# A fused feed-forward, state-space and feed-forward layer on one core: last scan group joined with the next layer's start, ranks by exclusive or, one weight split on another engine

**Trace summary.** How to read it: one execution, slowest core, us unless ns; L and a number is a source line. 1 busy time by engine, 2 the same in 40 slices (tenths; PEclk the granted TensorE clock), 3 DMA queues, 4 the chain that set the end, 5 groups by cost and what they waited for, 6 DMA issues and landing times.

```text
span 688.5 us, 11429 instructions
## 1 busy us (share of the span) xinstructions
PE 632.9 (92%) x3756; PEld 530.4 (77%) x3756; DVE 511.7 (74%) x1430; ACT 319.6 (46%) x577; POOL 306.8 (45%) x240
## 2 busy tenths in 40 slices
PE   0998899999997998999999999986988999999997
PEld 0777788988986976677686776845877889889887
DVE  3999877779896439687786877869799586586652
ACT  3653523524534436665466655653554435335322
POOL 1488674556624444333433344340153643644542
PEclk9999999999998999999999999999999999999999
DMA  9200200000000000000000000000000000000000
GB/s 337 90 2 1 69 2 1 1 1 1 1 0 1 1 1 0 1 1 2 0 0 0 0 0 0 0 1 0 1 1 1 0 31 0 30 0 0 30 1 31
DMA packets 6968, 11.12 MB, mean 16 GB/s; under 512 B 1040, under 2 KB 5904, under 8 KB 6544
## 3 DMA queue, kind: packets, MB, share of 16 engines
q1 hardware_dynamic: 6928, 10.63, 4.4%
HBM read 8.53 MB, written 2.10 MB: 15 GB/s over the span
## 4 chain that ended last, share of the span: by engine, by line
PE 59%; DVE 27%; issue 8%; ACT 2%; POOL 1%; SPq 1%; DVEq 0%; POOLq 0%; ACTq 0%
PE bank L1440 38%; PE bank L1585 16%; DVE work L813 5%; PE bank L1446 4%; DVE x L885 2%; DVE work L492 1%; DVE equal L586 1%; DVE work L610 1%; DVE work L855 1%; DVE equal L594 1%; DVE workr L720 1%; DVE work L598 1%; DVE work L588 1%; DVE equal L583 1%; DVE stats L503 1%
## 5 line engine op out<-in xcount | busy, mean ns | idle before, releaser
L1300 POOL TENSOR_TENSOR workr<-work,workr 128x512 fp32r<-128x512 f32 x64 | 102.3, 1599 | 163.4 <-ACT workr L995 163.3
L1585 PEld LDWEIGHTS bank<-wd,workr 128*128 128x128 f32 x768 | 102.6, 195 | 5.0
L1585 PE MATMUL bank<-wd,workr 128*128 128x256 f32 x768 | 104.6, 287 | 0.0
L1440 PE MATMUL bank<-workr,wg 128*128 128x512 f32 (+1 forms) x384 | 101.0, 398 | 1.1 <-DVE work L610 0.8
L1440 PE MATMUL bank<-workr,wu 128*128 128x512 f32 (+1 forms) x384 | 98.3, 391 | 0.0
L995 ACT ACTIVATE workr<-work 128x512 fp32r<-128x512 f32 x64 | 40.4, 630 | 105.1 <-PE bank L1585 61.5
L1446 PE MATMUL bank<-cst,work 128*128 128x128 f32 (+1 forms) x368 | 57.6, 281 | 32.2 <-DVE work L492 18.4
L1440 PEld LDWEIGHTS bank<-workr,wu 128*128 128x128 f32 x384 | 72.8, 190 | 15.6
L610 DVE SCALAR_TENSOR_TENSOR work<-work,bank 128x512 f32<-128x512 f32 x64 | 43.7, 683 | 52.0 <-PE bank L1440 23.1
L1446 PEld LDWEIGHTS bank<-cst,work 128*128 128x128 f32 (+1 forms) x368 | 43.2, 146 | 47.9 <-issue 30.6
L1440 PEld LDWEIGHTS bank<-workr,wg 128*128 128x128 f32 x384 | 69.1, 191 | 13.3 <-DVE work L610 1.2
(11 more groups left out here) (151 smaller groups left out, 1145.8 us busy)
## 6 DMA issues: line engine op xcount, KB each, us to landing
x<-in_u SPq DMA_DIRECT2D x4, 512.0 KB, 6.6
out<-x SPq DMA_DIRECT2D x3, 512.0 KB, 3.0
work<-in_wg SPq DMA_DIRECT2D x1, 1024.0 KB, 5.6
staged<-in_wu SPq DMA_DIRECT2D x1, 1024.0 KB, 7.7
staged<-in_wd SPq DMA_DIRECT2D x1, 1024.0 KB, 12.5
work<-in_win SPq DMA_DIRECT2D x1, 640.0 KB, 3.6
work<-in_de SPq DMA_DIRECT2D x1, 512.0 KB, 11.0
work<-in_ue SPq DMA_DIRECT2D x1, 512.0 KB, 11.7
```

The costliest lines, as they stand in the source:

```text
L1300: gp.tensor_tensor(gus[:, LO, n % 2, :], gu[:, n % 2, :], gus[:, HI, n % 2, :].bitcast(fp32), ALU.subtract)\
L1440: last = nc.tensor.matmul(out, lhsT, rhs, start=n == 0, stop=n == len(pairs) - 1)
L1585: last = nc.tensor.matmul(o, lhsT, rhs, start=u % NU == 0 and m == 0 and g % 2 == 0, stop=u == NU - 1 and m == 2, skip_group_check=True)
```

**Timings so far.**

- median of 3 runs: 689.25 us
- profiled execution, its own time: 690.26 us
- span in its trace: 688.5 us
- TensorE matmul (PE) busy: 632.9 us, 92%
- VectorE (DVE) busy: 511.7 us, 74%
- ScalarE (ACT) busy: 319.6 us, 46%
- GpSimd (POOL) busy: 306.8 us, 45%
- mean granted clock of TensorE: 0.987
- chain that ended last: PE 59%, DVE 27%, issue 8%

**Reference program.**

```python
x = u                                             # (1, 2048, 256)
x = x + 0.5 * ffn(layernorm(x))
x = x + attn(layernorm(x))
x = x + 0.5 * ffn(layernorm(x))

def ffn(h):                                       # inter 1024, 512 experts, 64 keys a side, top 8
    q = (h @ W_q).reshape(2, n, 64)
    s = einsum('tnd,tdk->tnk', q, keys)           # two lists of 64 key scores
    (sx, sy), (ix, iy) = top_k(s, 8)
    scores, pk = top_k((sx[:, :, None] + sy[:, None, :]).reshape(n, 64), 8)
    indices = (ix * 64 + iy) of the 8 best pairs  # clipped at 511 by the gather
    ew = silu(h . down_embed[indices]) * softmax(scores)
    return silu(h @ gate_w) * (h @ up_w) @ down_w + ew @ up_embed[indices]

def attn(h):                                      # d_inner 512, 8 heads of 64, state 64
    z, xBC, dt = split(h @ W_in.T)
    xBC = silu(causal_conv4(xBC))
    y = ssd_scan(x * dt, A * dt, B, C) + D * x
    return rmsnorm(y * silu(z)) * norm_w @ W_out.T
```

**Modification.** Three things are changed.

- The last scan group has its own functions (`last_group`) on VectorE, ScalarE and TensorE. Normalization, transposes, queries and the first products of layer 2's first two blocks stand between its steps; the inverse root for the first 12 tiles is worked out with that of the group before (`joint`), and that of the last four tiles later (`factors("rest")`). GpSimd leaves out the last state update, which nothing reads. The banks of layer 2's first transposes and queries are others.
- In routing, the comparison, multiplication and sum that gave a rank become an exclusive or on integers and a minimum; a table of codes is prepared once, and one small operation per block makes the code of each pick.
- The low half of the gate weight `wz` is subtracted by VectorE, two units later than GpSimd did it.

In the scan's first group one copy by ScalarE also stands earlier.

```diff
-SPLITS_A = [("win", win, "p"), ("wdt", wdt, "p"), ("wz", wz, "p")]
+SPLITS_A = [("win", win, "p"), ("wdt", wdt, "p"), ("wz", wz, "v")]
-NBANK = (6, 2, 6, 6)
-QBANK = (4, 5, 6, 6)
+NBANK = ((6, 2, 6, 6), (0, 0, 6, 6))
+QBANK = ((4, 5, 6, 6), (5, 7, 6, 6))
 # VectorE, routing
                 elif part == 3:
                     ch.wait()
+                    ch.do(v.scalar_tensor_tensor(pickcode[:, :, :], ixyf[:, 1, :, :], float(TOPK),
+                                                 first8[:, :].unsqueeze(1).to_broadcast([P, GT, TOPK]), ALU.mult, ALU.add))
...
-                    ch.do(v.tensor_scalar(least[:, :, :], least[:, :, :], -1.0, float(TOPK), ALU.mult, ALU.add))
+                    ch.do(v.tensor_scalar(limit[:, :, :], limit[:, :, :], CODE, None, ALU.add))
...
-                    ch.do(v.tensor_tensor(eq, iota[:, :].unsqueeze(1).unsqueeze(3).to_broadcast([P, 2, NKEY, TOPK]),
-                                          ixyf[:, 1, g:g + 2, :].unsqueeze(2).to_broadcast([P, 2, NKEY, TOPK]), ALU.is_equal))
-                    ch.wait()
-                    ch.do(v.tensor_tensor(eq, eq, rankw[:, :].unsqueeze(1).unsqueeze(1).to_broadcast([P, 2, NKEY, TOPK]), ALU.mult))
-                    ch.wait()
-                    ch.do(v.tensor_reduce(ranky[:, g:g + 2, :], eq, AX.X, ALU.add))
+                    ch.do(v.tensor_tensor(eq.bitcast(i32), iota[:, :].bitcast(i32).unsqueeze(1).unsqueeze(3).to_broadcast([P, 2, NKEY, TOPK]),
+                                          pickcode[:, g:g + 2, :].unsqueeze(2).to_broadcast([P, 2, NKEY, TOPK]), ALU.bitwise_xor))
+                    ch.wait()
+                    ch.do(v.tensor_reduce(firsty[:, g:g + 2, :], eq, AX.X, ALU.min))
...
 # VectorE, front_late
                 elif u == START + 2:
                     conv(0, 0, 3, None, True)
+                    split_lo(dve, v, "v", SPLITS_A[2:], len(SPLITS) + 2)
 # GpSimd, front_late
-                if u == START:
-                    split_lo_halves(pool, gp, "p", SPLITS_A[2:], len(SPLITS) + 2)
-                elif u == START + 3:
+                if u == START + 3:
 # VectorE, the last group
+            def last_group(b, q):
+                k, S1 = b * AG + 1, ffn_s[1]
+                dve.wait_ge(S["ss"], nth(b * AG))
+                first = Steps(joint, FACTOR, 1 - q)
+                ch.wait()
+                while first.n < FACTOR // 2:
+                    first()
+                scan_in(k)
+                while first.n < FACTOR:
+                    first()
+                ch.wait()
+                dve.wait_ge(S["xc"], nth(GROUPS * (CONVC + 1)))
+                dve.wait_ge(S["ydps"], nth(b * AG))
+                normalized(NORDER[0] * GT, xn[:, 0, :, :], GT, S1["xn"])
+                from_before(k, b, q, 0)
+                weights_of(k, 0)
+                scan_in(k + 1)
+                state_of(k)
+                normalized(NORDER[1] * GT, xn[:, 1, :, :], GT, S1["xn"])
+                transposed_lo(1, 0)
+                residual(b - 1, None, varc[:, 0, TILES + FIRST:TILES + FIRST + AG])
+                weights_of(k + 1, 1)
+                gated(k, q, 0)
+                transposed_lo(1, 1)
+                from_before(k + 1, b, q, 1)
+                gated(k + 1, q, 1)
+                dve.wait_ge(S1["hps"], nth(KD))
+                normalized(NORDER[2] * GT, xn[:, 0, :, :], GT, S1["xn"])
+                dve.wait_ge(S["ss"], nth(TILES))
+                norm = Steps(variance, RSQRT + 1, q)
...
+                step(0, 0, S1)
+                residual(b)
+                step(1, 0, S1)
+                factors("rest")
+                dve.wait_ge(S1["hps"], nth(2 * KD))
+                normalized(NORDER[3] * GT, xn[:, 1, :, :], GT, S1["xn"])
 # VectorE, ffn(1): routing(0, S, 0) and transposed_lo(1, 2) change places
 # TensorE, the last group
+            def last_group(b, q):
+                k, S1 = b * AG + 1, ffn_s[1]
+                tokens(k, b, q, 0)
+                pe.wait_ge(S["decays"], nth(b + 1))
+                output(k - 1)
+                from_before(k, q, 0)
+                tokens(k + 1, b, q, 1)
+                to_after(k)
+                pe.wait_ge(S["conv"], nth(GROUPS * CONVC))
+                first_rows(1, 0)
+                decay_sums(k + 1, 1)
+                within(k, q, 0)
+                pe.wait_ge(S1["hl"], nth(KD))
+                first_rows(1, 1)
+                from_before(k + 1, q, 1)
+                gated_t(k, 0)
+                pe.wait_ge(S["lx"], nth(2 * TILES))
+                first_query(1, 0)
+                within(k + 1, q, 1)
+                output(k)
+                pe.wait_ge(S["bt"], nth(TILES))
+                first_query(1, 1)
+                products(0, 0, S1, True)
+                gated_t(k + 1, 1)
+                output(k + 1)
```

More of the change, by code:

```diff
@@ L130, in program @@
         best = part("ffn", GT, TOPK)
+        pickcode = best.bitcast(i32)
         rest = part("ffn", GT, 64)
@@ L148, in program @@
         eqx = part("ffn", GT, XKEYS, TOPK)
-        least = part("ffn", GT, XKEYS)
+        limit = part("ffn", GT, XKEYS)
         exn = part("ffn", GT, XKEYS)
-        ranky = part("ffn", GT, NKEY)
+        firsty = part("ffn", GT, NKEY)
         W = part("ffn", GT, NEXP)
@@ L451, in _ @@
             TSETS = {"even": [0, 1, 2, 3, 8, 9, 10, 11], "odd": [4, 5, 6, 7, 12, 13, 14, 15],
-                     "most": list(range(8)), "last": list(range(8, 16))}
+                     "most": list(range(8)), "last": list(range(8, 16)), "rest": list(range(12, 16))}
             def pick(t, tset):
@@ L706, in sizes2, with start, transposed_lo @@
                 sizes0()
[L708 to L713, removed]
+            def start():
+                first_sums(0)
+                first_sums(1)
+                factors("even")
                 for n in (0, 1):
-                    normalized(NORDER[n] * GT, xn[:, n, :, :], GT, ffn_s[L]["xn"], between)
-            def transposed_lo(S, n):
+                    normalized(NORDER[n] * GT, xn[:, n, :, :], GT, ffn_s[0]["xn"])
+            def transposed_lo(L, n):
+                S = ffn_s[L]
                 for k in range(KD):
                     dve.wait_ge(S["h"], nth(n * KD + k + 1))
-                    v.tensor_tensor(hT[:, NORDER[n], LO, k, :], bank[NBANK[n] + k][:, :],
+                    v.tensor_tensor(hT[:, NORDER[n], LO, k, :], bank[NBANK[L][n] + k][:, :],
                                     hT[:, NORDER[n], HI, k, :].bitcast(fp32), ALU.subtract).then_inc(S["hl"], 1)
@@ L732, in ffn @@
                 if L == 0:
-                    start(0)
+                    start()
                     split_lo(dve, v, "v", SPLITS[:1], 0)
                     constants()
-                transposed_lo(S, 0)
-                transposed_lo(S, 1)
-                if L == 0:
+                    transposed_lo(L, 0)
+                    transposed_lo(L, 1)
                     for n in (2, 3):
                         first_sums(n)
[L741 to L748, removed]
+                    factors("odd")
+                    step(0, 0, S)
+                    dve.wait_ge(S["hps"], nth(KD))
+                    normalized(NORDER[2] * GT, xn[:, 0, :, :], GT, S["xn"])
+                    step(1, 0, S)
+                    dve.wait_ge(S["hps"], nth(2 * KD))
+                    normalized(NORDER[3] * GT, xn[:, 1, :, :], GT, S["xn"])
+                if L == 1:
+                    transposed_lo(L, 2)
                 routing(0, S, 0)
-                transposed_lo(S, 2)
+                if L == 0:
+                    transposed_lo(L, 2)
                 routing(0, S, 1)
@@ L879, in variance, with joint, residual @@
                 return rsqrt(step - 1, 1, varc[:, 1, 0:AG], varc[:, 1, AG:2 * AG], 1.0)
-            def residual(b, between=None):
+            FIRST = TILES - GT
+            def joint(step, q):
+                if step == 0:
+                    for t in range(FIRST):
+                        last = ch.do(v.bn_aggr(mv[:, t, :], stats[:, t, :]))
+                    return last
+                if step == 1:
+                    ch.do(v.tensor_scalar(varc[:, 0, FIRST:FIRST + AG], ss[:, q, :], 1.0 / DI, RMS_EPS, ALU.mult, ALU.add))
+                    return ch.do(v.tensor_scalar(varc[:, 0, 0:FIRST], mv[:, 0:FIRST, 1], LN_EPS, None, ALU.add))
+                if step < FACTOR - 1:
+                    return rsqrt(step - 2, 0, varc[:, 0, 0:FIRST + AG], varc[:, 0, TILES:TILES + FIRST + AG], 1.0)
+                return ch.do(v.tensor_copy(rstd[:, 0:FIRST], varc[:, 0, TILES:TILES + FIRST]))
+            def residual(b, between=None, inv=varc[:, 1, AG:2 * AG]):
                 dve.wait_ge(S["o"], nth(b * AG + AG))
                 for g in range(AG):
-                    v.scalar_tensor_tensor(x[:, b * AG + g, :], obuf[:, g, :], varc[:, 1, AG + g:AG + g + 1], x[:, b * AG + g, :],
+                    v.scalar_tensor_tensor(x[:, b * AG + g, :], obuf[:, g, :], inv[:, g:g + 1], x[:, b * AG + g, :],
```

(167 more changed lines are left out.)

91 lines of the change are left out of this document (35 added, 56 removed).

**After the run.** New time over old: 0.9829, so faster.

The changed kernel takes 679.64 us (median of 4, 677.76 to 682.93) where the kernel before took 690.68 us (median of 4 beside it). The ratio is 0.9829, 95% interval 0.980 to 0.9858: faster by 11.8 us (9.8 to 13.8), which is 1.7%.

The account below looks back on a forecast made before the run. TensorE was taken as the limit almost everywhere, with gains where it waits for VectorE. Seam 3, ranks 3.5 and 3, gate half 3.5 sum to 13 us off 689.25, about 676; predicted 676.5 us, range 670 to 683.5.

Parts of the forecast that it names:

- the gate half: End of layer 1: without GpSimd's subtraction, VectorE saves about 2 us and some slow clock goes too; 3.5 us in all.
- the seam: Between the last scan group and layer 2: filling TensorE's 5.15 us idle of 460 to 480 gains about 3 us.
- the ranks: Routing in the opening blocks: dropping the multiplication by the ranks gains 3.5 us in layer 1 and 3 us in layer 2.
- VectorE paces the opening block of each layer: Two opening blocks: VectorE sets the pace; TensorE idles 5.04 us of 40 to 60 and 5.23 us of 500 to 540.
- the new operations cost what the replaced ones did: Routing: exclusive or and minimum priced like the comparison and sum they replace; an added 128x32 operation at 0.2 us.
- its rival: VectorE's new order delays the scan's chain some 8 us and layer's routing; half-rate integer operations: about 693 us; slower 0.04.

**Why the prediction was right.**

The forecast was 676.5 us with a range of 670 to 683.5; 679.64 us was measured, 11.8 us faster where 13 were summed. The main cause of the gain is the shorter ranks on VectorE, which made TensorE wait less at three places and kept its clock up behind them: put alone into the kernel before they save 9.1 us (6.9 to 11.3), and the changed kernel without them saves 5.2 us (3.0 to 7.3) of 11.8. The total came out, but the terms for the gate half and the seam were too large and those for the ranks too small, so that its closeness is in part luck.

**That VectorE paces the opening block of each layer: right, but not at the wait that was named, and put too small.** The ranks were put at 3.5 and 3 us, 6.5 in all. TensorE waited for a VectorE result behind the last rank work, 2.8 us in layer 1 and 3.0 us in layer 2; in the changed kernel these waits are 0.2 us and none. The expert and down products behind each wait then ran at full clock. From the first expert product to the second, 4.78 us before (granted clock 0.72 over the first 6 us) became 3.52 us at 1.00 in layer 1, and 4.80 us (0.72 again) became 3.26 us in layer 2. Wait and clock together come to 3.9 and 4.5 us. For layer 1 the prediction read its 3.5 us from the idle 5.04 us between 40 and 60 us. Those are waits ahead of the ranks, 4.23 us of them for the low halves of the block's last query, and they stayed: 5.12 us are idle there in the changed kernel. Layer 2's wait for these low halves stayed too (2.0 us before, 2.7 after). Taking the ranks back costs 11.8 - 5.2 = 6.6 us, with about 2 us to either side of both figures. That this meets the 6.5 us confirms no size: the 6.6 also hold the ranks' part at the end of layer 1, which the prediction left out, less a loss at the start.

**That the new operations cost what the replaced ones did: right.** The exclusive or took 1214 ns and the minimum 1220 ns, like the comparison and the sum; the added 128x32 operation took 0.18 to 0.26 us.

**That the subtraction of the gate weight's low half on GpSimd made the wait at the end of layer 1: the step that failed.** The prediction gave all of that wait to it, 3.5 us with the clock, and held the ranks hidden in the loops. With the subtraction back on GpSimd and the ranks short, the wait for the convolution was 1.67 us instead of 3.48; with the subtraction on VectorE and the old ranks it was 1.74 us; with both changed 0.29 us. Each does half of it. The ranks of the last routing are not hidden, because the scan's raw step sizes stand behind them in VectorE's program. In the kernel before, VectorE made them at 205.77 us, right behind the multiplication and the sum; ScalarE then needed an exponent, two more activations and a table load of 1.28 us before the activation that VectorE waited for, 3.17 us in all. Without the multiplication all of this comes forward (the step sizes to 204.16 us). Of the 5.81 us that this stage gained, 3.19 are the wait and 2.62 the products behind it, which ran at full clock (0.81 over the 18 us around before, 1.00 after). With the short ranks and the subtraction still on GpSimd the stage gained 4.44 us, so that moving the subtraction adds 1.4 us to it in the traces and not 3.5. In the whole time, taking the move back costs 11.8 - 8.9 = 2.9 us, with intervals that overlap.

**The seam (layer 2's start inside the last scan group): put at 3 us, 1.5 to 1.9 us where the clock stayed up.** In two pairs of kernels that differ in this stage by the seam alone and kept TensorE at full clock, the way from the start of the last scan group to the last query of layer 2's opening block took 57.80 us with the old seam and 55.95 with the new one (old ranks), and 57.85 and 56.31 us (short ranks). TensorE's idle 5 us were filled, but the new order waits elsewhere: 1.56 and 1.65 us for VectorE in the last group, 1.75 us in layer 2's first units, and 2.67 us instead of 2.03 for the last query's low halves. Taking the seam back out costs 2.9 us (8.9 us of saving without it), again with overlapping intervals, and the clock fell at another place in that kernel's trace; so the 2.9 us don't confirm the 3. In the profiled execution of the changed kernel the seam gained nothing by then (57.92 us), since the clock fell to 0.72 in the last group (456 to 462 us). The delay that the prediction named as its rival did happen: the scan's own last output came 8.0 us later against the scan. No cost of it shows in these stages, as layer 2's first products stood ahead of it.

**Left out of the sum: two small losses.** One more operation on a table (0.67 us) stood ahead of the first low halves, and the small one behind it took 0.74 us where it had taken 0.16; TensorE waited 1.30 us for the first query where it had waited 0.21. ScalarE's earlier copy in the first scan group moved a wait of 1.90 us to the next transposes, where it was 2.39 us, and the clock fell behind it: 13.80 us instead of 12.05 for that stretch, 12.04 with the copy put back, and 12.38 with the early copy in a kernel whose clock stayed up. Neither shows in the total time of a kernel that undoes it (saving 12.3 us in both, with intervals of about 2.5 us to either side).

VectorE's stretched operations bear on all of this. The multiplication by the table, with two inputs in SBUF, took 1.23 us by itself and 1.64 to 2.21 us in the opening blocks beside GpSimd, while the reductions with one input took 1.22 us there as well. The comparison ahead of it, also with two inputs, took 1.21 us where it started at 54.95 us, just ahead of a GpSimd subtraction (54.98 us); there the subtraction took 1.76 us, and 0.74 at 49.24 us. The Trainium skill, page "SBUF — State Buffer", section "SBUF: two separate sides", says that VectorE with two SBUF inputs and GpSimd take turns at a shared port pair, held by whichever starts first for its whole instruction; the trace agrees. So an operation taken off VectorE can be worth more than its own duration, and where it stands beside GpSimd matters.

**What to carry to other kernels.**

Look in the profile for the waits of the busiest engine, and follow the engine waited for back through its own program: an operation there costs whatever stands behind it, even inside a loop where it looks hidden. Price a wait with the slow clock behind it, and not by its length alone. Several small parts of one change can share one wait, so that each by itself seems to be worth more, or less, than its share; take parts back one at a time and also put the largest in alone.

**What the runs showed of the hardware.**

Behind a wait of the same length TensorE's clock fell in one kernel's trace and not in another's. Behind a wait of 2.39 us in the first scan group the granted clock of the 10 us around was 0.83 in four kernels and 1.00 in a fifth (the tables prepared later). Behind one of 1.89 or 1.90 us it was 1.00 in the kernel before and with the copy back, and 0.72 with the ranks alone, over a stretch of 12 us. Behind 1.67 or 1.74 us it was 1.00 with the gate half on GpSimd and 0.91 with the old ranks (18 us). Behind the waits of 1.56 and 1.65 us in the last scan group it was 0.72 over 6 us in the changed kernel and in that with the tables prepared later, and 1.00 with the gate half on GpSimd. A fall cost 1.3 to 2.6 us in the places measured above, as much as the smaller parts of this change, so one profiled execution doesn't settle what such a part is worth.
